# Decay inputs ahead of the projections, two gate projections beside the decays, decay mask on VectorE, other PSUM banks

### What is the reference?

```
xn = layernorm(x);  h = rmsnorm(layernorm(xn))
q, k, v = silu(conv4(h @ Wq)), silu(conv4(h @ Wk)), silu(conv4(h @ Wv));  q, k = l2norm(q)/sqrt(32), l2norm(k)
g = -exp(A_log) * softplus(h @ Wa + dt_bias);  beta = sigmoid(h @ Wb)
for each token: S = S*exp(g);  S = S + k (v - kS)*beta;  o = qS          # 4 heads, 32 x 64 states
o = rmsnorm(o) * silu(h @ Wg);  x2 = xn + o @ Wo;  attn = gelu(layernorm(x2) @ W2 + b2) + x2
ffn = shared gelu experts + top 4 of 16 routed experts, weighted by softmax(xn @ router)
out = x + attn + ffn                                                       # x: 32 x 256 x 128, float32
```

### What does the change do?

Of the token inputs, the halves `xnT` are turned each before one of the `rms` sums, and ScalarE copies them then. The small products `ab` go ahead of the key projection in each half, and the last key tap's second half stands behind the logarithm. The router goes ahead of the decays' columns; `mcum` is formed in two halves. The mask is no longer added by two matmuls with the identity but multiplied in by VectorE after the exponential. Two of the four gate projections stand before and behind the decay matmuls. ScalarE takes both key and query SiLUs at once, then the first gate's SiLU, and only then the last tap of the first value half. The query convolution stays on VectorE.

```diff
@@ bank_plan
-    for n, (b2, hf) in enumerate(((0, 0), (0, 1), (1, 0), (1, 1))):
-        put((4, 5, 0, 1)[n], "ogate", b2, hf)
+    for n in range(len(STEPS)):
+        put(4 + n % 2, "up", n)
+    for hf in range(2):
+        put(2 + hf, "ogate", 1, hf)
     for q in range(PARTS):
-        put(2 + q, "mergeX", q)
+        put((6, 2, 3, 4)[q], "mergeX", q)
...
@@ ScalarE
+            take_xnT(0)
             for hf in range(2):
                 act.wait_ge(*full_of("rms", hf))
...
-            last_tap(0)
+            take_xnT(1)
+            last_tap(0, (0,))
             act.wait_ge(zabs_ready, 1)
...
+            last_tap(0, (1,))
             last_tap(1)
-            take_xnT(0)
-            take_xnT(1)
             act.wait_ge(*full_of("sums"))
             act.activation(esums[:, :], bank("sums")[:, 0:3 * NCH], ACT.Exp).then_inc(emptied("sums"), 1)
-            exp_of("decay", decay)
             act.wait_ge(*copied("router"))
             act.activation(er[:, :], lsh, ACT.Exp).then_inc(er_ready, 1)
+            exp_of("decay", decay)
             exp_of("fromst", fromst)
             act.preload_act_table_set("silu_and_others")
...
             silu(0)
+            silu(1)
+            silu_gate(0)
             last_tap(2)
-            silu(1)
...
@@ VectorE
-            run(keys, 2)
+            run(keys, 1)
             dve.wait_ge(*full_of("ab"))
...
-            run(keys)
+            run(keys, 1)
             dve.wait_ge(*full_of("columns"))
-            two = bank("columns")[:, 0:2 * NCH].rearrange("p (k c) -> p k c", k=2)
-            dve.tensor_copy(cols[:, :], bank("columns")[:, 0:2 * NCH]).then_inc(cols_ready, 1)
-            dve.tensor_tensor(chunks(mcum), bc_last(two[:, 0], C), bc_mid(cst[:, C_UPTO:C_UPTO + C], NCH), ALU.mult) \
-                .then_inc(emptied("columns"), 1)
-            run(queries, 1)
+            dve.tensor_copy(cols[:, :], bank("columns")[:, 0:2 * NCH]).then_inc(emptied("columns"), 1)
+            dve.wait_ge(*copied("columns"))
+            for hf in range(2):
+                cut = slice(hf * NCH // 2, (hf + 1) * NCH // 2)
+                dve.tensor_tensor(chunks(mcum)[:, cut], bc_last(cols[:, cut], C),
+                                  bc_mid(cst[:, C_UPTO:C_UPTO + C], NCH // 2), ALU.mult).then_inc(mcum_ready, 1)
...
+            run(keys)
+            run(queries, 5)
+            for hf in range(2):
+                dve.wait_ge(*copied("decay", hf))
+                cut = chunks(half(decay, hf))
+                dve.tensor_tensor(cut, cut, cst[:, C_UPTO:C_UPTO + C].unsqueeze(1).broadcast_to([P, NCH // 2, C]), ALU.mult) \
+                    .then_inc(decay_masked, 1)
             run(queries)
...
             for q in range(PARTS):
-                run(values, 1)
+                if q:
+                    run(values, 1)
                 pairs(q)
+            run(values, 1)
...
@@ TensorE
+            turn_input("xnT", xn[:, :], xn_ready, 4, 0)
             rms(0)
+            turn_input("xnT", xn[:, :], xn_ready, 4, 1)
             rms(1)
-            turn_input("xnT", xn[:, :], xn_ready, 4, 0)
...
                 pe.wait_ge(hn_ready, hf + 1)
+                decays_and_betas(hf)
                 one(("qkv", 0, hf), wproj[:, 0:P], half(hn[:, :], hf))
-                for t in range(4 * hf, 4 * hf + 4):
-                    ins = pe.matmul(bank("ab")[:, t * 2 * H:(t + 1) * 2 * H], hn[:, t * P:(t + 1) * P],
-                                    wproj[:, W_AB:W_AB + 2 * H], start=True, stop=True)
...
+            one(("ogate", 0, 0), wproj[:, W_G:W_G + P], half(hn[:, :], 0))
+            pe.wait_ge(*copied("columns"))
             room("sums")
...
-            over = bc_mid(above[:, :], HALF // C)
             for hf in range(2):
-                room("decay", hf)
-                pe.matmul(bank("decay", hf), ident, over, start=True, stop=False)
-                pe.matmul(bank("decay", hf), cst[:, C_LATER:C_LATER + P], half(mcum, hf), start=False, stop=True) \
-                    .then_inc(filled("decay", hf), 1)
+                pe.wait_ge(mcum_ready, hf + 1)
+                one(("decay", hf), cst[:, C_LATER:C_LATER + P], half(mcum, hf))
             for hf in range(2):
                 one(("fromst", hf), cst[:, C_HEAD:C_HEAD + P], half(mcum, hf))
+            one(("ogate", 0, 1), wproj[:, W_G:W_G + P], half(hn[:, :], 1))
             project(2)
...
-                if q < 2:
-                    one(("qkv", 3, q), wproj[:, 3 * P:4 * P], half(hn[:, :], q))
+                if q in (0, 2):
+                    one(("qkv", 3, q // 2), wproj[:, 3 * P:4 * P], half(hn[:, :], q // 2))
...
-            project(0, "ogate", W_G)
             project(1, "ogate", W_G)
```

More of the change, by code:

```diff
@@ L72, in bank_plan @@
     for b, job in ((0, ("xsT", 0)), (1, ("xsT", 1)), (2, ("xnT", 0)), (3, ("xnT", 1)), (4, ("rms", 0)), (5, ("rms", 1)),
[L73 to L76, removed]
+                   (4, ("ab",)), (6, ("qkv", 0, 0)), (7, ("qkv", 0, 1)), (0, ("qkv", 1, 0)), (1, ("qkv", 1, 1)),
+                   (5, ("router",)), (4, ("columns",)), (2, ("ogate", 0, 0)), (3, ("ogate", 0, 1)), (4, ("sums",)),
+                   (6, ("decay", 0)), (7, ("decay", 1)), (4, ("fromst", 0)), (5, ("fromst", 1)),
+                   (6, ("qkv", 2, 0)), (7, ("qkv", 2, 1)), (0, ("qkv", 3, 0)), (1, ("gateT",)), (1, ("qkv", 3, 1))):
         put(b, *job)
     for q in range(PARTS):
-        put((6, 7, 4, 5)[q], "pairs", q)
-    put(5, "qtok")
-    put(4, "qcol")
-    for n, (b2, hf) in enumerate(((0, 0), (0, 1), (1, 0), (1, 1))):
-        put((4, 5, 0, 1)[n], "ogate", b2, hf)
+        put((4, 5, 2, 3)[q], "pairs", q)
+    put(3, "qtok")
+    put(2, "qcol")
+    for n in range(len(STEPS)):
+        put(4 + n % 2, "up", n)
+    for hf in range(2):
+        put(2 + hf, "ogate", 1, hf)
     for q in range(PARTS):
-        put(2 + q, "mergeX", q)
+        put((6, 2, 3, 4)[q], "mergeX", q)
     for q in range(PARTS):
@@ L91, in bank_plan @@
         put(2 + 2 * (c % 2), "so", c)
-    for n in range(len(STEPS)):
-        put(6 + n % 2, "up", n)
     put(6, "w2rows")
@@ L116, in chunks @@
         def chunks(ap):
-            return ap.rearrange("p (c i) -> p c i", c=NCH)
+            return ap.rearrange("p (c i) -> p c i", i=C)
         def by_seq(ap):
@@ L196, in build @@
         sq = norm_[:, 0:N]
-        ssq, rsq, lane_brr, ssq_col, r_col, beta_rr, qtok, above = (
-            norm_[:, 2 * N + n * NCH:][:, 0:NCH] for n in range(8))
+        ssq, rsq, lane_brr, ssq_col, r_col, beta_rr, qtok = (
+            norm_[:, 2 * N + n * NCH:][:, 0:NCH] for n in range(7))
         kv, qg, kcol = norm_[:, 0:NCH * KV_W], norm_[:, 3 * N:4 * N], hn
@@ L261, in build @@
             sem(n) for n in ("zabs_ready", "zexp_ready", "zln_ready", "decay_beta_ready"))
-        cols_ready, mcum_ready, esums_ready = sem("cols_ready"), sem("mcum_ready"), sem("column_exps_ready")
+        mcum_ready = sem("mcum_ready")
         tap_ready = [sem(f"last_tap{b}_ready") for b in range(4)]
         act_ready = [sem(f"silu{b}_ready") for b in range(4)]
-        above_ready = sem("above_ready")
+        decay_masked = sem("decay_masked")
         sq_ready, ssq_ready, scales_ready = sem("squares_ready"), sem("key_sums_ready"), sem("key_scales_ready")
@@ L355, in key_scales @@
                     .then_inc(pool_chain, 1)
-                pool.wait_ge(cols_ready, 1)
+                pool.wait_ge(*copied("columns"))
                 pool.wait_ge(*copied("sums"))
@@ L384, in link, with last_tap @@
                 act.wait_ge(act_chain, chain[0])
-            def last_tap(b4):
+            def last_tap(b4, halves=(0, 1)):
                 w = vecs[:, V_CONV + TAPS * b4 + PAD:V_CONV + TAPS * b4 + TAPS]
-                for hf in range(2):
+                for hf in halves:
                     act.wait_ge(*full_of("qkv", b4, hf))
@@ L446, in _, with silu_gate @@
                 .then_inc(zln_ready, 1)
+            last_tap(0, (1,))
             last_tap(1)
-            take_xnT(0)
-            take_xnT(1)
             act.wait_ge(*full_of("sums"))
             act.activation(esums[:, :], bank("sums")[:, 0:3 * NCH], ACT.Exp).then_inc(emptied("sums"), 1)
-            exp_of("decay", decay)
             act.wait_ge(*copied("router"))
             act.activation(er[:, :], lsh, ACT.Exp).then_inc(er_ready, 1)
+            exp_of("decay", decay)
             exp_of("fromst", fromst)
             act.preload_act_table_set("silu_and_others")
+            def silu_gate(b2):
+                for hf in range(2):
+                    act.wait_ge(*full_of("ogate", b2, hf))
+                    act.activation(half(ogate[:, b2 * N:(b2 + 1) * N], hf), bank("ogate", b2, hf), ACT.Silu) \
+                        .then_inc(emptied("ogate", b2, hf), 1)
             silu(0)
+            silu(1)
+            silu_gate(0)
             last_tap(2)
-            silu(1)
+            act.wait_ge(*full_of("gateT"))
```

(53 more changed lines are left out.)

### What does the profiler show before the change?

How to read it: one execution, slowest core, us unless ns; L and a number is a source line. 1 busy time by engine, 2 the same in 40 slices (tenths; PEclk the granted TensorE clock), 3 DMA queues, 4 the chain that set the end, 5 groups by cost and what they waited for, 6 DMA issues and landing times.

```text
span 144.8 us, 4755 instructions; the slowest of 8 cores (139.4 to 144.8 us)
## 1 busy us (share of the span) xinstructions
PE 115.9 (80%) x2077; PEld 71.5 (49%) x2106; DVE 98.3 (68%) x286; ACT 61.7 (43%) x111; POOL 18.4 (13%) x22
## 2 busy tenths in 40 slices
PE   0028996999459999999976999779999999998420
PEld 0014464744146736433445446657777785856220
DVE  0677569962635699999999916512245968799971
ACT  3027737013971673576994000123156456711220
POOL 3000000000000006900000000000005031661500
PEclk9999999658955999999997555899999999999975
DMA  3895000000000049999900000000000000000005
GB/s 110 179 261 210 2 0 0 0 0 5 0 0 5 23 100 215 220 213 217 199 2 11 0 5 5 0 5 5 5 5 5 5 5 0 5 0 0 0 2 145
DMA packets 4212, 7.83 MB, mean 54 GB/s; under 512 B 736, under 2 KB 3168, under 8 KB 3680
## 3 DMA queue, kind: packets, MB, share of 16 engines
q1 hardware_dynamic: 4192, 7.54, 22.0%
HBM read 6.94 MB, written 0.59 MB: 52 GB/s over the span
## 4 chain that ended last, share of the span: by engine, by line
PE 68%; DVE 14%; issue 5%; ACT 5%; DMA 3%; POOL 2%; DVEq 1%; SPq 0%; ACTq 0%
PE ps L977 20%; PE ps L1017 12%; PE ps L1197 7%; PE ps L1170 5%; PE ps L1136 5%; PE ps L1185 4%; PE ps L1085 3%; DMA xin<-in_x_dram 3%; PE ps L1228 3%; PE ps L1067 2%; DVE region_conv L633 2%; PE ps L1068 2%; PE ps L982 1%; DVE ttb L917 1%; PE ps L1100 1%
## 5 line engine op out<-in xcount | busy, mean ns | idle before, releaser
L1017 PE MATMUL ps<-hid,wdown 128*128 128x512 f32 x36 | 23.2, 741 | 0.0
L977 PE MATMUL ps<-xnT,wup 128*128 128x512 f32 x36 | 17.0, 617 | 0.1
L500 ACT ACTIVATE region_wu<-ps 128x384 f32<-128x384 f32 x8 | 3.9, 490 | 25.0 <-PE ps L1170 25.0
L413 ACT ACTIVATE hid<-ps 128x512 f32<-128x512 f32 x18 | 10.7, 596 | 7.1 <-PE ps L977 6.9
L977 PE MATMUL ps<-hn,wproj 128*128 128x512 f32 x24 | 12.8, 652 | 0.1
L354 POOL TENSOR_TENSOR region_norm<-region_norm,small 128x32 f32<-128x32 f32 x1 | 5.4, 5421 | 53.5 <-DVE region_norm L763 53.5
L977 PEld LDWEIGHTS ps<-xnT,wup 128*128 128x128 f32 x36 | 5.7, 188 | 9.0 <-ACT hid L413 7.5
L982 PE MATMUL ps<-cst,region_first 128*128 128x128 f32 x8 | 2.0, 431 | 10.0 <-DVE region_first L592 10.0
L847 DVE TENSOR_TENSOR inv_turned<-gdiag,ps 128x128 f32<-128x128 f32 x8 | 2.3, 284 | 10.5 <-PE ps L1185 10.5
L633 DVE SCALAR_TENSOR_TENSOR region_conv<-ps,vecs,region_conv 128x506 f32<-128x506 f32 (+2 forms) x12 | 8.4, 736 | 1.3 <-ACT region_conv L391 1.3
L339 POOL TENSOR_TENSOR omr<-oms,epsq 128x8 f32<-128x8 f32 x4 | 1.6, 390 | 59.4 <-DVE oms L857 59.4
(11 more groups left out here) (168 smaller groups left out, 235.5 us busy)
## 6 DMA issues: line engine op xcount, KB each, us to landing
gates<-scratch_gate_dram SPq DMA_DIRECT2D x4, 512.0 KB, 8.7
region_first<-scratch_gate_dram SPq DMA_DIRECT2D x4, 512.0 KB, 15.8
wup<-in_wup_dram SPq DMA_DIRECT2D x1, 576.0 KB, 7.8
wdown<-in_wdown_dram SPq DMA_DIRECT2D x1, 576.0 KB, 8.9
xin<-in_x_dram SPq DMA_DIRECT2D x2, 256.0 KB, 4.0
out_dram<-xin SPq DMA_DIRECT2D x2, 256.0 KB, 2.7
cst<-in_consts_dram SPq DMA_DIRECT2D x1, 416.0 KB, 5.1
hid<-in_wproj_dram SPq DMA_DIRECT2D x1, 388.0 KB, 6.0
```

Source lines behind the costliest of these rows:

```text
L413: act.activation(hid[:, n * HALF:(n + 1) * HALF], bank("up", n), ACT.Gelu) \
L977: pe.matmul(bank(*job), lhs, rhs, start=True, stop=True).then_inc(filled(*job), 1)
L1017: ins = pe.matmul(bank("yT", hf), wdown[:, m * P:(m + 1) * P], hid[:, n * HALF:(n + 1) * HALF], start=(m == 0), stop=(m == BLKS - 1))
```

### How long did it take before?

| | before |
|---|---|
| time, median of 3 runs | 149.62 us (147.49 to 150.92) |
| the profiled execution | 146.54 us |
| its span, slowest core (all cores) | 144.8 us (139.4 to 144.8) |
| TensorE matmul busy in the span | 115.9 us (80%) |
| VectorE busy | 98.3 us (68%) |
| ScalarE busy | 61.7 us (43%) |
| granted TensorE clock, mean by core | 0.887 to 0.926 |

### What was predicted before the run?

It took one chain to bound the kernel where the change acts: decay matmuls, exponentials, ScalarE's table load and the SiLUs releasing the pairs. Sum: 149.6 - 4 - 1 = 144.6 us; predicted 144.8 us, range 141.5 to 149.0.

### What happened to the run time?

Change in run time: -2.6%.

| | before | after |
|---|---|---|
| time, median of 4 runs each | 148.56 us (147.29 to 150.92) | 143.47 us (142.55 to 143.91) |
| the profiled execution | 146.54 us | 143.46 us |
| its span, slowest core (all cores) | 144.8 us (139.4 to 144.8) | 141.6 us (138.1 to 141.6) |
| TensorE, VectorE, ScalarE busy | 115.9, 98.3, 61.7 us | 114.0, 99.5, 61.6 us |
| granted TensorE clock, mean by core | 0.887 to 0.926 | 0.881 to 0.906 |

The medians differ by 5.1 us; the ratio is 0.9735, with a 95% interval of 0.9677 to 0.9794. Ratios here take undisturbed executions alone (those in which neither die fell behind the other at a lower clock), medians take all, and so the two give somewhat different gains.

A forecast was written before the change was run, and what follows sets the result against it.

The forecast's parts named there:

- The mask matmuls, 3.5 us: Decay chain ahead of the pairs: removing TensorE's two mask matmuls, the first about 1.87 us, takes 3.5 us off.
- The tap between the SiLUs, 1.25 us on the path: ScalarE before the pairs: the value tap between the two pairs of SiLUs now follows them, bringing the pairs 1.25 us earlier.
- The later second key tap and the earlier small products, taken to cancel: Before the decay chain: the second key tap waiting behind the logarithm cancels the gain of the earlier `ab`.
- VectorE's mask, 0.7 us of its 1.4 us on the path: VectorE before the last query tap: two added mask multiplications take 1.4 us, of which half, 0.7 us, shows.
- The pairs 4 us earlier: Start of the pairs: 3.5 + 1.25 - 0.7, about 4 us earlier, at 37.5 us, and the expert stage with them.
- the later stages as they were: Stages behind the pairs: they keep their order; no further gain or loss was put in the sum for them.
- Half of the gate projections, 1 us at the merge: Behind the up projections: half of 3.60 us moves into TensorE's waiting time; about 1 us of that 1.8 reaches the merge.
- way to no gain: Last query SiLU delayed until about 41 us, pairs unmoved, lower clock longer in the merge: 151 us; slower given 0.11.

### Why was the prediction right, and where its steps missed?

**The main cause, shown.** The experts' stage (the up projections) starts 5.3 us earlier, at 44.05 instead of 49.38 us in the median core. Of this, 3.2 us is the earlier start of the pairs, and 2.1 us is a shorter pair stage, 6.5 instead of 8.7 us, whose matmuls run at a granted clock of 1.0 instead of 0.69 in the slowest core. With only the mask put back on TensorE the kernel takes 146.22 us and starts the pairs 1.95 us later; with only the value tap put back between the SiLUs, 148.10 us; with only the two gate projections put back behind the up projections, 146.06 us; the changed kernel takes 143.47 us. These three come from a chip on which the kernel before took 1.0 us more than beside the change, so up to 1 us of each difference can be the chip's. Even with that taken off, the three losses add up to 7 us, more than the gain, so the parts are not a sum: two of the three act through the time for which TensorE stands idle before the pairs. The mask matmuls and the tap shorten the path to the pairs, and the shorter idle time keeps the pairs at the higher clock.

**The total.** Forecast were 144.8 us and a clear gain; measured were 143.47 us against 148.56 us. By the stages of the profiled executions 3.2 us were gained up to the pairs where about 4 were forecast, 2.1 us in the pair stage where none was, 1.6 us between the up projections and the merge where 1 was, and 4.0 us were lost in the merge where none was: 2.9 us at the first chunk instead of 5. That the medians nevertheless differ by 5.1 us, close to the forecast, is in part luck: misses of both signs cancel, and the medians differ by 2 us more than the two profiled executions do. The sum gave 144.6 us; no reason was stated for the 0.2 us on top of it.

**The mask matmuls, 3.5 us: right in size, too large on the path.** In the kernel before the two mask matmuls (L1067) took 1.87 and 1.71 us, 3.6 us together, among the decay (L1068) and `fromst` (L977) matmuls:

```profile
30.08 1.71 PE ps L1068 x2
31.78 1.71 PE ps L1067 x2
33.49 0.90 PE ps L1068 x2
34.39 1.73 PE ps L977 x4
```

But the stretch from the first of these matmuls to the start of the last exponential shrank only from 7.9 to 5.9 us (28.21 to 36.14, then 28.49 to 34.39 us), and putting the mask back moved the pairs by 1.95 us. The step took it that the other four matmuls keep their time. They took 4.3 us before and 5.9 us after: with the mask gone, more of their time lies at the lower clock, and the mean granted clock of the stretch fell from 0.67 to 0.63.

**The tap between the SiLUs, 1.25 us on the path: right in place, and far too small in what hangs on it.** The stretch from the table load to the pairs shrank from 4.8 to 3.7 us (36.76 to 41.57, then 35.01 to 38.67 us), as in every core. But with the tap alone put back the kernel lost 4.6 us in the median time and 3.2 us at the first chunk.

**The later second key tap and the earlier small products, taken to cancel: they did.** The first of the decay matmuls starts at 28.0 instead of 27.8 us in the median core.

**VectorE's mask, 0.7 us of its 1.4 us on the path: none was.** It runs from 32.18 us, and the last query tap ends at 34.26 us, while ScalarE's table for the SiLUs is loaded only at 36.29 us.

**The pairs 4 us earlier, and the later stages as they were: the step that failed.** The pairs came 3.2 us earlier, and the pair stage was taken to keep its length. TensorE idled 3.75 us before the pairs in every core of the kernel before, and 1.74 us after the change. With 3.75 us, seven of eight cores ran part of the pairs at the lower clock; with 1.74 us one did. With the gate projections put back the idle time was 2.60 us and seven cores fell, for a shorter while; with the tap put back it was 2.89 us and five fell. In that last run the five needed 8.0 to 9.3 us for the pairs and the three others 6.5 us, in one execution. The Trainium skill, "TensorE: Matmul & The Clock Gate", Part 1 on the clock gate, has it that "the default state is throttled, and activity releases the throttle". The pairs agree with that on the whole, with less idle time ahead of them in the change and the higher clock in seven of eight cores instead of one; but 2.89 us went with both outcomes in one execution, and what decides in a single core stays open.

**Half of the gate projections, 1 us at the merge: too small.** From the first up projection to the merge the median core takes 21.1 us instead of 22.7 us, so that 1.6 of the 1.8 us reached the merge. With the two projections put back the merge's first products start 3.3 us later, of which 1.5 us had come about by the up projections, in the pair stage; at the second products 1.0 us of this part is left.

**The later stages as they were: not the merge.** The lead of 7.0 us at the merge is 2.9 us at the first chunk. From the merge's first products to the first chunk the changed kernel takes 18.9 to 19.7 us in its eight cores, at a granted clock of 0.57 to 0.61; the kernel before took 13.2 to 17.7 us, at 0.63 to 1.00. From 70.4 to 85.3 us, within that stage, the change is granted 0.50 in seven cores and 0.51 in one. Two cores over this stage (us, TensorE busy, granted clock, DMA share, GB/s), after first:

```profile
core 0: us, PE busy (x), PEclk, DMA share, GB/s
65.79:85.12 19.33, 17.03 (x523) 0.59 0.02 4
...
core 4: us, PE busy (x), PEclk, DMA share, GB/s
64.46:84.12 19.66, 17.36 (x523) 0.57 0.01 4
```

```profile
core 0: us, PE busy (x), PEclk, DMA share, GB/s
70.49:87.95 17.46, 15.75 (x523) 0.63 0.02 4
...
core 4: us, PE busy (x), PEclk, DMA share, GB/s
72.45:85.65 13.20, 10.84 (x524) 1.00 0.02 4
```

The clock falls around the end of an idle time of 2.30 us, in which TensorE of all eight cores waits for a bank that the gate's SiLU empties. The prediction had the lower clock in the merge only as its way to no gain; it came, and the gain came all the same. That this bank alone is the cause did not hold: with the merge in other banks TensorE idled 1.0 to 2.4 us at about the same place, the clock fell as well, and the second products came only 0.9 us earlier. Behind the bank stands a second wait, with no releaser in the trace, that ends 2.4 to 2.9 us after a packet of the instruction queue; code that comes in late would fit it and was not tested. Why the clock falls in the merge of every core of the change, and stayed at 1.00 in two cores of the kernel before, is open.

### What carries over to other kernels?

A gap on TensorE in front of a dense stage is to be priced twice: its own length, and the stage behind it at the lower clock; here 1.25 us of ScalarE work ahead of the pairs cost 3.2 us at the first chunk and 4.6 us in the median time. Work that has to be done anyway, such as a projection, is well placed in such a gap, whereas repeated work put there went with a third clock level and 154.35 us. Work taken off a stretch that starts at the lower clock can save less than it took there, since the rest may then run at that clock for longer: here 3.6 us of matmuls were worth 2 us. And a kernel's gain is best followed stage by stage through all cores: misses of 2 and 4 us lay hidden in a total that was forecast to within 1.4 us.

### What did the runs show of the hardware?

- In the merge TensorE counted as busy for 14.90 of 14.90 us and was granted 0.50 throughout. So busy time as the profile counts it did not bring the clock back there; what would have, the runs do not show.
- Cores of one chip that run one program at once can differ in the pair stage's clock, and the kernel's time follows the unluckiest: 137.2 and 145.4 us in one execution with the tap put back.
- With two repeated projections per core, just before the pairs, the granted clock was 0.81 in four of eight cores, from the pairs on and again behind the merge. The changed kernel never had that level in the profiled execution; cores 4 to 7 of the kernel before, one whole die, had it for about 5 us around the end of the up projections.
- The cores held so came as neighbours: 2, 3, 6 and 7 in the traced execution with the repeated projections; by mean clocks of 0.77 to 0.80, all eight, 2 to 5 and 2 to 7 in its three others, and 4 and 5 in one execution of the kernel before with the mask moved to VectorE.
- Idle times of TensorE without a releaser in the merge, 29 in the eight cores of the kernel before and of the changed kernel with other merge banks, all end 2.2 to 2.9 us after a packet of the instruction queue.
